# One-hot table lookups with eight plain fp32 products instead of sixteen fp32r products on halves

### What does this kernel compute?

```
e = stack([tbl_f[ids[:, f]] for f in range(26)], axis=1)          # 512 x 26 x 128
combined = concatenate([dense[:, None, :], e], axis=1)            # 512 x 27 x 128
pairs = einsum('bfd,bgd->bfg', combined, combined)[:, upper]      # 512 x 351
h = concatenate([dense, pairs, dense], axis=1)
h = maximum(h @ W_top1 + b_top1, 0)                               # 607 -> 512
h = maximum(h @ W_top2 + b_top2, 0)                               # 512 -> 256
y = h @ W_top3                                                    # 256 -> 1
```

### Which lines change?

Both halves of a table, the copy to PSUM and the subtraction go away, with their buffers and semaphores. TensorE multiplies the table as it comes from HBM, in plain fp32, with a `select` that is now fp32 too. VectorE compares with row numbers in SBUF for every slice; before, slices 1 and 5 of tables 3 to 10 read them from PSUM. ScalarE still builds slice 7. A table's buffer and its ids are loaded anew once its products are done, no longer once it is split. On TensorE the turnings (2,1) and (2,2) each move one step back, and on ScalarE the placing of group (2,1) moves behind `keep(1)`.

```diff
-        select = [sb(f"select{i}", [P, KS, B], fp32r) for i in range(2)]
+        select = [sb(f"select{i}", [P, KS, B]) for i in range(2)]
-        table_hi = [sb(f"table_hi{i}", [P, KS, D], fp32r) for i in range(2)]
-        table_lo = [sb(f"table_lo{i}", [P, KS, D], fp32r) for i in range(2)]
...
-    AGAINST_PSUM = [[]] * 3 + [[1, 5]] * (NS - 3)
+    BY_ACT = [7]
+    BY_DVE = [k for k in range(KS) if k not in BY_ACT]
+    ORDER = BY_DVE[:-1] + BY_ACT[:-1] + BY_DVE[-1:] + BY_ACT[-1:]
+    AGAINST_PSUM = [[]] * NS
...
                 if i >= RAW:
-                    sp.wait_ge(lo_done, parts_done(i - RAW))
-                    sp.wait_ge(select_done, (KS - 1) * (i - RAW + 1))
-                    sp.wait_ge(select_act, i - RAW + 1)
+                    sp.wait_ge(table_used, i - RAW + 1)
+                    sp.wait_ge(select_done, len(BY_DVE) * (i - RAW + 1))
+                    sp.wait_ge(select_act, len(BY_ACT) * (i - RAW + 1))
...
-            def split(i, ks):
-                if i in COPIED_BY_ACT:
-                    dve.wait_ge(hi_copied_act, act_copies(i))
-                else:
-                    dve.wait_ge(hi_copied, pe_copies(i, ks.start))
-                nc.vector.tensor_tensor(table_lo[i % 2][:, ks, :], table[:, i % RAW, ks, :],
-                                        both[:, ks, :], ALU.subtract).then_inc(lo_done, 1)
...
             def look_up(i):
...
-                for ks in K_GROUPS[i]:
-                    for part, done in ((table_hi, hi_done), (table_lo, lo_done)):
...
-                            op = nc.tensor.matmul(
-                                looked_up_place(i), part[i % 2][:, k, :], select[i % 2][:, k, :],
...
+                for n, k in enumerate(ORDER):
...
+                    op = nc.tensor.matmul(looked_up_place(i), table[:, i % RAW, k, :], select[i % 2][:, k, :],
+                                          start=(n == 0), stop=(n == KS - 1))
                 op.then_inc(table_used, 1)
...
             turn(index_of[2, 0])
             grams(0)
+            grams(1)
             turn(index_of[2, 1])
-            grams(1)
+            layer1(0, [0], tile_order(0)[:M1 // 2])
             turn(index_of[2, 2])
-            layer1(0, [0], tile_order(0)[:M1 // 2])
             grams(2, range(FILLS - 1))
```

More of the change, by code:

```diff
@@ L41, in build_tower @@
     fp32 = mybir.dt.float32
-    fp32r = mybir.dt.float32r
     int32 = mybir.dt.int32
@@ L89, in parts @@
         return [slice(0, KS // 2), slice(KS // 2, KS)] if i == 0 else [slice(0, KS)]
[L91 to L99, removed]
     assert KS == 8
-    K_GROUPS = [[[0, 1, 2, 3], [4, 5, 7], [6]] if i == 0 else [[k] for k in range(KS)] for i in range(NS)]
-    AGAINST_PSUM = [[]] * 3 + [[1, 5]] * (NS - 3)
[L107 to L115, removed]
+    BY_ACT = [7]
+    BY_DVE = [k for k in range(KS) if k not in BY_ACT]
+    ORDER = BY_DVE[:-1] + BY_ACT[:-1] + BY_DVE[-1:] + BY_ACT[-1:]
+    AGAINST_PSUM = [[]] * NS
     FIRST_GRAM = 2 * GROUPS
@@ L162, in build_tower @@
         zeros = sb("zeros", [P, B], mybir.dt.bfloat16)
-        distance = sb("distance", [P, B])
+        distance = sb("distance", [P, len(BY_ACT), B])
         pair_rows = sb("pair_rows", [PAIR_P, LAST, BLOCKS, P])
         ident = sb("ident", [P, P])
-        ident_r = sb("ident_r", [P, P], fp32r)
         w1d = sb("w1d", [D, 2, H1])
@@ L212, in build_tower @@
         ident_done = sem("ident_done")
-        ident_r_done = sem("ident_r_done")
         row_int_done = sem("row_int_done")
@@ L218, in build_tower @@
         gathered = [[sem(f"gathered{half}_{n}") for n in range(NG)] for half in range(2)]
[L219 to L222, removed]
         select_done = sem("select_done")
@@ L431, in _, with select_act_part @@
         def _(act):
-            def split(i):
+            def select_act_part(i):
+                act.wait_ge(ids_rep_in[i % RAW], 16 * (i // RAW + 1))
+                if i >= 1:
+                    act.wait_ge(select_act, len(BY_ACT) * i)
+                for at, k in enumerate(BY_ACT):
+                    nc.scalar.activation(distance[:, at, :], ids_rep[:, i % RAW, :], ACT.Abs,
+                                         bias=minus_row_id[:, k:k + 1]).then_inc(distance_done, 1)
                 if i >= 2:
                     act.wait_ge(table_used, i - 1)
-                for ks in parts(i):
-                    if ks.stop < KS:
-                        act.wait_ge(first_part_in, 16)
-                    else:
[L440 to L458, removed]
+                for at, k in enumerate(BY_ACT):
+                    act.wait_ge(distance_done, len(BY_ACT) * i + at + 1)
+                    nc.scalar.activation(select[i % 2][:, k, :], distance[:, at, :], ACT.Relu, bias=1.0,
+                                         scale=-1.0).then_inc(select_act, 1)
             def place_dense(c):
@@ L508, in activate1 @@
                                          bias=b1[:, m:m + 1]).then_inc(h1_act, 1)
-            split(0)
             act.wait_ge(row_id_done, 2)
-            select_last(0)
-            split(1)
-            select_last(1)
+            select_act_part(0)
+            select_act_part(1)
             for i in range(NS):
@@ L519, in _ @@
                     place_last()
[L520 to L523, removed]
                 for n in range(turned_by[i - 1] if i else 0, turned_by[i]):
@@ L527, in _ @@
                 if i + 2 < NS:
-                    select_last(i + 2)
+                    select_act_part(i + 2)
                 if i == NS - 2:
@@ L532, in _ @@
             keep(0)
+            keep(1)
             place_group(index_of[2, 1])
-            keep(1)
             load_second(0)
@@ L563, in make_select @@
                     dve.wait_ge(table_used, i - 1)
-                for k in range(KS - 1):
-                    if k in LOW_BEFORE[i]:
-                        split(i, parts(i)[LOW_BEFORE[i].index(k)])
+                for k in BY_DVE:
                     if k in AGAINST_PSUM[i]:
@@ L652, in _ @@
             nc.vector.memset(zeros[:, :], 0.0).then_inc(zeros_done, 1)
-            dve.wait_ge(ident_done, 2)
-            nc.vector.tensor_copy(ident_r[:, :], ident[:, :]).then_inc(ident_r_done, 1)
             dve.wait_ge(row_int_done, 1)
@@ L693, in _ @@
         def _(pe):
[L694 to L704, removed]
             def look_up(i):
@@ L709, in look_up @@
                     pe.wait_ge(table_placed, (i - BANKS) // 2 + 1)
-                for ks in K_GROUPS[i]:
-                    for part, done in ((table_hi, hi_done), (table_lo, lo_done)):
[L712 to L722, removed]
-                            op = nc.tensor.matmul(
-                                looked_up_place(i), part[i % 2][:, k, :], select[i % 2][:, k, :],
-                                start=(part is table_hi and k == ks[0] == 0),
-                                stop=(part is table_lo and k == ks[-1] and ks is K_GROUPS[i][-1]))
+                if i == 0:
+                    pe.wait_ge(first_part_in, 16)
+                else:
+                    pe.wait_ge(table_in[i % RAW], 16 * (i // RAW + 1))
+                for n, k in enumerate(ORDER):
+                    if i == 0 and k == KS // 2:
+                        pe.wait_ge(table_in[0], 16)
+                    if k in BY_ACT:
+                        pe.wait_ge(select_act, len(BY_ACT) * i + BY_ACT.index(k) + 1)
+                    else:
+                        pe.wait_ge(select_done, len(BY_DVE) * i + BY_DVE.index(k) + 1)
+                    op = nc.tensor.matmul(looked_up_place(i), table[:, i % RAW, k, :], select[i % 2][:, k, :],
+                                          start=(n == 0), stop=(n == KS - 1))
                 op.then_inc(table_used, 1)
@@ L833, in _ @@
                                  start=True, stop=True)
-            pe.wait_ge(ident_r_done, 1)
-            copy_hi(0, parts(0)[0])
+            pe.wait_ge(ident_done, 2)
             for i in range(NS):
```

### Where does the old version spend its time?

The page is one execution under the profiler, slowest core; times in us unless marked ns, Lnnn a source line. Parts: engine busy times, 40 slices in busy tenths (PEclk is TensorE's granted clock), DMA queues, the critical chain, the costliest instruction groups (busy, mean ns, idle before and its releaser), DMA issues.

```text
span 103.1 us, 2667 instructions
## 1 busy us (share of the span) xinstructions
PE 96.0 (93%) x1062; PEld 77.7 (75%) x1062; DVE 69.5 (67%) x152; ACT 58.0 (56%) x90; POOL 63.1 (61%) x70
## 2 busy tenths in 40 slices
PE   5998999999999999999997999969999999998980
PEld 2355787886888678878785999848989988896960
DVE  4389799999999999999971857435155225331232
ACT  4067798889969969997996466124211311340020
POOL 3777787777777787777777777777777600022000
DMA  1899688985778867896764529375494421121000
GB/s 28 233 333 393 176 343 230 240 291 165 266 185 268 272 158 276 143 374 233 223 202 136 177 57 211 88 167 164 100 221 103 125 58 43 46 64 24 0 0 1
DMA packets 11403, 17.57 MB, mean 170 GB/s; under 512 B 5898, under 2 KB 6170, under 8 KB 11392
## 3 DMA queue, kind: packets, MB, share of 16 engines
q1 hardware_dynamic: 7959, 12.78, 41.7%
q0 software_dynamic: 1984, 3.97, 13.3%
q10 hardware_dynamic: 1449, 0.67, 2.5%
HBM read 15.71 MB, written 1.70 MB: 169 GB/s over the span
## 4 chain that ended last, share of the span: by engine, by line
PE 57%; DVE 22%; DMA 10%; issue 5%; SPq 2%; ACT 1%; ACTq 0%; DVEq 0%
PE gram L723 18%; PE gram L761 11%; DVE select L572 11%; PE mlp L806 8%; DMA table_memory<-in_table_rows 6%; PE gram L823 5%; PE turned L737 5%; DVE table_lo L581 5%; DVE select L568 4%; PE gram L775 4%; DMA pair_rows<-last_scratch 2%; PE gram L806 2%; PE mlp L701 2%; DMA last_scratch<-products_last 2%; DVE products_last L308 1%
## 5 line engine op out<-in xcount | busy, mean ns | idle before, releaser
L415 POOL DMA_INDIRECT rows<-in_every_table,ids x30 | 32.0, 1067 | 10.1 <-issue 8.8
L421 POOL DMA_INDIRECT rows<-in_every_table,ids_every x30 | 28.9, 965 | 9.1 <-issue 9.1
L723 PE MATMUL gram<-select,table_lo 128*128 128x512 f32 x88 | 34.1, 397 | 0.4 <-DVE table_lo L581 0.3
L723 PE MATMUL gram<-select,table_hi 128*128 128x512 f32 x88 | 34.4, 401 | 0.0
L572 DVE TENSOR_SCALAR select<-ids_rep,row_id 128x512 fp32r<-128x512 int32 x61 | 27.4, 490 | 1.5 <-DMA ids_rep<-in_ids_select 1.5
L723 PEld LDWEIGHTS gram<-select,table_lo 128*128 128x128 f32 x88 | 16.5, 188 | 5.1 <-DVE table_lo L581 1.7
L723 PEld LDWEIGHTS gram<-select,table_hi 128*128 128x128 f32 x88 | 16.5, 188 | 3.1
L441 ACT CAST table_hi<-table_memory 128x1024 fp32r<-128x1024 f32 (+1 forms) x12 | 11.7, 979 | 8.6 <-DMA table_memory<-in_table_rows 4.5
L581 DVE TENSOR_TENSOR table_lo<-table_memory,mlp 128x1024 fp32r<-128x1024 f32 (+1 forms) x12 | 13.5, 1124 | 0.8 <-PE mlp L701 0.8
L761 PE MATMUL gram<-feats 128*54 128x54 f32 x384 | 11.7, 215 | 1.0 <-issue 0.8
L761 PEld LDWEIGHTS gram<-feats 128*54 128x54 f32 x384 | 10.6, 130 | 2.3 <-issue 1.7
(11 more groups left out here) (61 smaller groups left out, 93.2 us busy)
## 6 DMA issues: line engine op xcount, KB each, us to landing
table_memory<-in_table_rows SPq DMA_DIRECT2D x10, 512.0 KB, 5.6
ids_rep<-in_ids_select SPq DMA_DIRECT2D x11, 256.0 KB, 4.4
pairs_scratch<-products SPq DMA_DIRECT2D x4, 216.0 KB, 3.3
w1p<-in_w_pairs SPq DMA_DIRECT2D x3, 252.0 KB
table_memory<-in_table_rows SPq DMA_DIRECT2D x2, 256.0 KB, 4.3
w1d<-in_w_dense SPq DMA_DIRECT2D x2, 256.0 KB, 4.1
w<-in_w SPq DMA_DIRECT2D x2, 256.0 KB
rows<-in_every_table,ids POOLq DMA_INDIRECT x30, 5.1
```

The costliest lines, as they stand in the source:

```text
L415: pool.indirect_dma_start(rows[:, c % 2, n, :], None, every_table, bass.IndirectOffsetOnAxis(ids[:, col:col + 1], 0), element_offset=first ...
L421: pool.indirect_dma_start(rows[:, c % 2, n, :], None, every_table, bass.IndirectOffsetOnAxis(ids_every[:, c - FIRST_STRIPPED, n:n + 1], 0) ...
L723: op = nc.tensor.matmul(looked_up_place(i), part[i % 2][:, k, :], select[i % 2][:, k, :], start=(part is table_hi and k == ks[0] == 0), st ...
```

### How long did it take before?

| | |
|---|---|
| time, median of 3 | 104.85 us (104.53 to 105.34) |
| the profiled execution's own time | 104.93 us |
| its span in the profile | 103.1 us |
| busy: TensorE / weight loads / VectorE / ScalarE / GpSimd | 96.0 / 77.7 / 69.5 / 58.0 / 63.1 us |
| lookup products, `table_hi` / `table_lo` | 88 / 88 |
| chain that ended last: TensorE / VectorE / DMA | 57% / 22% / 10% |
| mean granted TensorE clock | 1.00 |

### What did the forecast say?

VectorE, then TensorE, was to bound the lookups, which would end near 51 instead of 55.8 us; waiting for GpSimd's gathers would shrink that gain of up to 5 us to about 1.4, giving 103.4 us, range 102.2 to 104.8.

### Did it help?

Slower: a run takes 28.4% more time than it did.

The changed kernel took 133.92 us (median of 10 runs, 133.06 to 134.81), the kernel before in the same comparison 104.52 us (median of 10). The ratio is 1.284, with a 95% interval of 1.278 to 1.290: slower by 28%. The profiled execution's span grew from 103.1 to 131.0 us. Some executions of a kernel are slow, by over 1.5% against its fastest, and do not enter the ratio.

What follows compares the result with a forecast made beforehand.

Steps and rivals of the forecast that it cites:

- What bounds the kernel: Lookups: VectorE sets the pace until about 34.5 us, TensorE from there; without the split VectorE needs about 2.8 us a table.
- The price of a plain fp32 product: Lookups on TensorE: a plain fp32 product of 512 columns takes about 0.46 us, eight the same 3.7 us a table.
- That GpSimd's gathers would cap the gain: After the lookups: TensorE waits for group (2,2)'s gathers, landing near 63.3 us; the gain shrinks from up to 5 to 1.4 us.
- The way to a slower kernel: Lookups: 512 columns cost over twice 256, 0.55 us a product, 4.4 a table, ending near 107 us; chance of slower 0.07.

### Why was the prediction wrong?

The main cause: TensorE takes 0.859 us for a plain fp32 product of 512 columns, and took 0.460 us for the two fp32r products that it replaces. Eighty-eight of them take 75.6 us (11 x 6.87) in place of 40.5 us (11 x 3.68). With the plain products put alone into the kernel before it took 137.28 us, beside 104.73 unchanged; with the plain products alone exchanged for fp32r pairs in the changed kernel its profiled execution took 103.10 us. The prediction was 103.4 us, 102.2 to 104.8; the changed kernel took 133.92.

- **What bounds the kernel: right.** The prediction had VectorE set the pace until about 34.5 us and TensorE from there. In the changed kernel VectorE spends 31.8 us on selects and waits 36.5 us for TensorE to free their buffers, so it left the path, as predicted.
- **The price of a plain fp32 product: the step that failed.** The prediction priced it as "plain fp32 products of 256 columns took 1.91 / 8 = 0.24 us", and put about 0.46 us for 512 columns, so that eight products would cost a table the same 3.7 us as before; a table took 6.87 us. Doubling for twice the columns was sound (twice 0.24 is 0.48, a small slip beside the error); the 8 were not products but records. That stretch is the second layer of one chunk, a loop over `M1 = 512 / 128 = 4` slices, so four products left eight records, and one of 256 columns took 1.91 / 4 = 0.48 us. The same layer of the chunk before took 1.73 us, 0.216 a record and 0.43 a product (in the stretch of 1.91 us the first record took longer than the others, 0.45 us against 0.38), and twice that is 0.86 us, as measured at 512 columns. The other fp32 lines of the page said the same: 384 records on the pair products of three chunks, where the program has 3 x 4 x 8 x 2 = 192. The Trainium skill, "FP8 and Floating Point Precision", section "TensorE Precision Notes", states that true fp32 takes four passes through the array. This case's trace agrees: at the full granted clock (2.4 GHz) 0.859 us are 2,062 cycles for 512 columns, about four a column, and 0.230 us of an fp32r product are 552, about one.
- **The halves were the cheap form.** Two fp32r products take about two cycles a column together, a plain one about four. What they save on each slice, 0.859 - 0.460 = 0.40 us, comes 88 times, 35.1 us in all. Against it stand 2.8 us for the copies of the high half (12 x 0.23), some 2.6 us that TensorE waited or was slowed in the lookups of the kernel before (49.2 us of stage for 46.6 us of work: 11 x 3.68 + 2.8 + 30 turnings of 0.11) and 0.6 us by which it began later there (6.65 against 6.06 us). That leaves 29.1 us; the lookup stage of the changed kernel ended 29.2 us later.
- **That GpSimd's gathers would cap the gain: did not act in the changed kernel, shown in another.** The prediction let the last gather of group (2,2) land near 63.3 us because GpSimd would be slowed by about 1 us, and TensorE wait for it. With fp32r pairs in the changed kernel it landed at 63.39 us, and TensorE waited for it. That the two times agree is luck in part, as two misses cancel: the slowdown was twice what was supposed (that gather was issued 60.53 - 58.46 = 2.07 us later), and it landed 2.86 us after its issue in place of 3.8. The prediction also had the lookups end near 51 us; in that kernel they ended at 52.8, with 2.0 us in which TensorE waited for gathers of chunks 0 and 1; the prediction had left such waits out. In the changed kernel itself the lookups run to 85 us, long after those gathers, so nothing of this reaches its time.
- **The way to a slower kernel: right direction, wrong mechanism and size.** The prediction feared that 512 columns cost more than twice 256, 0.55 us a product and 107 us. A record of 512 columns takes 0.429 us and one of 256 columns 1.73 / 8 = 0.216, so twice the columns cost twice the time and no more. The price is in the data type, not in the width.
- **The two turnings moved.** They lie behind the lookup stage, where the changed kernel was 1.3 us quicker to the end. How much of that is their doing was not tested.

### What carries over to other kernels?

Before dividing a stretch of the trace by its count, compare the count with the loop of the program: in these traces each plain fp32 product left two records, and the time of one product is that of both. A 0/1 matrix times an fp32 table split in two fp32r halves costs TensorE a little over half of the plain fp32 product (0.46 against 0.86 us for 512 columns), so where TensorE is near its limit, as here, the splitting can pay for itself even when it loads VectorE and ScalarE. Relieving the engine that sets the first part of a stage is worth only what the next limits leave, here TensorE's own 3.68 us a table and then a stream of gathers on GpSimd, where for most of the kernel one issue begins 0.30 us after the one before has ended.

### What did the runs show of the hardware?

- Transposes of fp32 data are not doubled: 60 turnings in the program, 60 records in every run, 0.44 / 4 = 0.11 us each for 128 columns, while fp32 products of the same kernels leave two records each.
- GpSimd's gather issues lengthen beside VectorE's selects that read SBUF, and not beside the split. In the kernel before, the issue at 33.35 us ran wholly beside the split of 33.24 to 34.45 us and took 0.94 us; the one at 12.78 us ran beside selects alone and took 1.25 us; where the selects were done, issues took 0.94 to 0.95 us. Issues of chunks 0 and 1 took 1067 ns on average there, 1153 ns in the changed kernel with fp32r pairs, where all selects of VectorE read SBUF and the split is gone, and 1067 ns again in the changed kernel itself, whose selects are spread over 80 us.
- With a single fp32r product a slice in the changed kernel, TensorE's granted clock fell and rose again. Each line is a stretch from us to us: its length, then busy us of each engine with its records, granted clock, DMA share and GB/s.

```profile
core 0: us, PE busy (x) PEld busy (x) DVE busy (x) ACT busy (x) POOL busy (x), PEclk, DMA share, GB/s
12.00:14.00 2.00, 2.00 (x9) 1.13 (x7) 1.46 (x4) 1.50 (x2) 1.70 (x2) 1.00 0.93 307
14.00:16.00 2.00, 0.55 (x3) 0.14 (x1) 1.50 (x4) 1.35 (x2) 1.59 (x2) 1.00 1.02 375
16.00:18.00 2.00, 0.47 (x1) 0.18 (x1) 1.84 (x7) 0.00 (x0) 1.50 (x2) 0.51 1.01 352
18.00:20.00 2.00, 1.21 (x4) 0.83 (x5) 2.00 (x6) 0.23 (x1) 1.69 (x2) 0.50 0.88 334
20.00:22.00 2.00, 2.00 (x6) 1.61 (x5) 0.61 (x2) 1.67 (x3) 1.39 (x3) 0.50 0.23 72
22.00:24.00 2.00, 2.00 (x10) 1.51 (x10) 0.82 (x3) 0.89 (x1) 1.69 (x2) 0.79 0.26 66
24.00:26.00 2.00, 2.00 (x12) 1.57 (x11) 2.00 (x6) 1.91 (x4) 1.47 (x2) 1.00 0.50 129
```

  TensorE was busy for 0.55 of the 2 us before the fall, waiting for gathers; the clock then stood at its lower level (1.2 GHz, 0.50) from 16 to 22 us and was back at the upper one (2.4 GHz, 1.00) from 24 us, after TensorE had been busy without a pause since 20 us. It fell again for the stretch from 54 to 56 us (0.50), after 0.96 us of work in 4 us. In the kernel before, the stretch from 20 to 35 us had TensorE busy for 14.64 of 15 us at 1.00.
